# Attention of a two-layer Macaron block on one Trainium2 core: causal scores of four heads as one block in four PSUM banks, with TensorE and VectorE in a new order around it

## The chip, the core and the metric

One core of one Trainium2 chip runs the whole program. Five engines work side by side, each through its own list of instructions in order: TensorE (PE; its weight loads are shown apart as PEld), VectorE (DVE), ScalarE (ACT), GpSimd (POOL) and SyncE (SP), which issues DMA transfers. They meet at semaphores: an instruction raises one when it is done, another waits until it has reached a count. Matmuls write to PSUM, eight banks of 512 float32 per partition; VectorE and ScalarE read them from there. The metric is device time in microseconds (us).

## What is computed

The program is a chain of six stages with residuals: a mixture of experts, a gated slot attention over 16 sequences of 256 tokens, again experts, a feed-forward with looked-up weights, a gated recurrence, and again the feed-forward. The change is in the attention alone. For each head, with T = 256 tokens and M = 64 slots, it computes

```
z   = cumlogsumexp(s, axis=2)
g   = exp(concatenate([z[:, :, :1], z[:, :, :-1]], axis=2) - z)
p   = exp(s - z)
ok  : hk = hk * g_t + k_t p_t^T ;  ok_t = q_t hk        (over time)
pv  = softmax(ok, axis=-1)
ov  : hv = hv * g_t + p_t v_t^T ;  ov_t = pv_t hv       (over time)
o   = rmsnorm(ov) * g_norm_weight * silu(x @ Wg)
out = o @ Wo
```

The kernel does not run the recurrence. With e = exp(s) and Z its running sum, both passes are causal attentions: first masked scores k·q times e, divided by Z; then, with the softmax weights divided by Z, masked scores e·pz times v.

## The kernel before

`attention` works through N = 64 groups of four heads (HQ = 4): 16 sequences (B), four groups each (QPB = 4). A loop `for n in range(N)` is written out by hand once for each engine, and TensorE works on group n and on the projections of group n + 1 in turn. One turn of this loop is called an iteration here. What TensorE does in it are these helpers:

- `value`, `slots`, `query`, `key`, `gate`: projections of the normalised sequence, in three float32r matmuls each (high times high, high times low, low times high). They share the banks psA0 and psA1.
- `turn_stream`: once in four iterations, transposes of the next normalised sequence to psC0. ScalarE (`high_of_stream`) and VectorE (`low_of_stream`) take its high and low part from there to lnT, which all projections of the next sequence read.
- `causal_scores`: for one head, three 128x128 blocks of scores out of a contraction over 64 rows; heads 0 and 2 lie in rows 0 to 63, heads 1 and 3 in rows 64 to 127. `scores_a` makes k·q of group n + 1, `scores_b` makes e·pz of group n. The bank is psB[h % 2], so only two heads fit at once.
- `slots_read` (to psC0), `turn_back` (psC1), `turn_weights` (psC0), `turn_exps` (transposes of e to psC1), `over_j` (scores times v, to psD), `turn_output` (psD), `output`.

VectorE's `masked` multiplies each head's scores with the causal mask on their way to SBUF. Its other large steps are `running_sum` and `invert` (Z and 1/Z), `low_of_output`, `add_output`, `gated_output`, `gate`, `normalise_stream`. The tile `at` (also called `bt`) holds the four masked heads, of both kinds in turn, 384 columns each. The semaphores of these steps are at_ps and bt_ps (a head's scores are in PSUM), at_ok and bt_ok (masked), ok_ps, pzt_ok, et_ps and et_ok (turned exponentials written, and copied), oth_ok and otl_ok (high and low part of the turned output), ln_ok, lnTh_ok and lnTl_ok (sequence normalised; high part; low part).

The order of each engine is that of the code; no scheduler moves anything.

Of the kernel before, what the change touches and what calls it, by code (L numbers as in the profile page):

```python
# [16 lines left out]
ALU = mybir.AluOpType  # L17
# [699 lines left out]
def attention(nc, cst, w, tag, stream_a, stream_b, x_out, indices, looked_up):  # L717
# [10 lines left out]
    with ExitStack() as ctx:  # L728
# [37 lines left out]
        psD = mem.ps("psD", [P, 2, 512])  # L766

# [21 lines left out]
        with nc.Block() as block:  # L789
# [93 lines left out]
            def _(act):  # L883
# [41 lines left out]

                high_of_stream(0)
                value(0, 0)
                exp_s(0)
                value(0, 1)
                query(0)  # L930
                key(0)
# [3 lines left out]
                for n in range(N):  # L935
                    ahead = n + 1 < N
                    if ahead:
                        value(n + 1, 0)
                        exp_s(n + 1)
# [10 lines left out]
                    for t in range(TT):  # L950
                        if t == 0:
                            act.wait_ge(ov_ps, n + 1)
                        else:
                            act.wait_ge(o1_ok, TT * n + 1)
                        nc.scalar.activation(sq[:, t * HQ * DV:(t + 1) * HQ * DV], psD[:, t, :], ACT.Square).then_inc(sq_ok, 1)  # L955
                    if ahead:
                        gate_tanh(n + 1, 0)
                        if (n + 1) % QPB == QPB - 1 and n + 2 < N:
# [5 lines left out]
            def _(dve):  # L964
# [39 lines left out]
                def masked(n, heads, ps_ready, done):  # L1004
                    for h in heads:
                        dve.wait_ge(ps_ready, HQ * n + h + 1)
                        nc.vector.tensor_tensor(out=at[:, h, :], in0=psB[h % 2][:, 0:3 * P],  # L1007
# [37 lines left out]
                masked(0, (0, 1), at_ps, at_ok)  # L1045
                gate(0, 0)
                gate(0, 1)
                masked(0, (2, 3), at_ps, at_ok)
                for n in range(N):
                    b, q = divmod(n, QPB)  # L1050
                    ahead = n + 1 < N
                    dve.wait_ge(ok_ps, n + 1)
                    dve.wait_ge(rz_ok, NH * n + NH)
                    nc.vector.tensor_tensor(out=flat(okn), in0=psC[0], in1=flat(rz[:, :, :]), op=ALU.mult).then_inc(okn_ok, 1)
                    if ahead:
                        clip(n + 1)
# [4 lines left out]
                                            op=ALU.subtract).then_inc(sub_ok, 1)  # L1061
                    dve.wait_ge(pe_ok, n + 1)
# [3 lines left out]
                                                   op0=ALU.mult, op1=ALU.mult).then_inc(es_ok, 1)  # L1066
                    if q == 2 and b + 1 < B:
                        moments_of_stream(b + 1)
                    dve.wait_ge(ezt_ps, n + 1)
                    nc.vector.tensor_tensor(out=flat(pzT[:, :, :]), in0=psC[0], in1=flat(rz[:, :, :]), op=ALU.mult).then_inc(pzt_ok, 1)  # L1070
# [6 lines left out]
                    masked(n, (2, 3), bt_ps, bt_ok)  # L1077
                    if ahead:
# [25 lines left out]
            def _(pe):  # L1104
                ident = cst["ident"][:, :]

                def turn_stream(b):
                    pe.wait_ge(ln_ok, TT * b + TT)
                    if b > 0:
                        pe.wait_ge(pzt_ok, QPB * b - 1)  # L1110
# [831 lines left out]
```

## Time and profile before

| | us |
|---|---|
| median of three runs | 2971.13 (2964.53 to 2974.62) |
| the profiled execution | 2975.17 |
| its span, first to last instruction | 2973.5 |
| attention in it | about 387 to 1934 |
| TensorE busy, attention (390 to 1932) | 1518.0 of 1542 |
| VectorE busy there | 1199.5 |
| ScalarE busy there | 496.5 |
| mean granted clock there | 0.99 |

The span is that of the profiled execution; 1.7 us lie around it. "Busy" for TensorE is the time in which at least one matmul is under way. Since matmuls overlap, what one of them costs is read from the distance of two starts, not from its duration.

### The profile page before, as it was taken

The page shows a single profiled execution, that of the slowest core. Times are in us where ns is not written, and L with a number is a line of the kernel's source. Part 1 is how long each engine was busy: PE and PEld are TensorE (multiplying, and loading weights), DVE is VectorE, ACT ScalarE, POOL GpSimd, SP SyncE. Part 2 cuts the span into 40 slices and gives each one's busy share as a digit, 9 for nine tenths or more (in the row PEclk, how much of TensorE's full clock was granted, in tenths as well). Part 3 has the DMA queues.
Part 4 walks back from the last instruction along what each step waited for, and adds up shares of the span by engine and source line. Part 5 has one row for each costly group of instructions (what it writes and reads, how often), then busy time and mean ns, then how long its engine had stood idle before and what let it go on. Part 6 is the DMA issues. An engine that isn't in the chain of part 4 may idle for free. (4 is left out here: it accounts for less than half of the span.)

```text
span 2973.5 us, 46242 instructions
## 1 busy us (share of the span) xinstructions
PE 2515.5 (85%) x17244; PEld 2143.9 (72%) x17244; DVE 1756.3 (59%) x3538; ACT 890.2 (30%) x1886; POOL 1260.4 (42%) x1258
## 2 busy tenths in 40 slices
PE   6464579999999999999999999863654799796998
PEld 5343468888888888888888888753443688675787
DVE  5322248777777778777778878653222444364543
ACT  6222223333333333333333333252221222231322
POOL 2276724445555444455554444512884211242000
PEclk9988889999999999999999999955997899898999
DMA  6598700000000000000000000065995211111110
GB/s 225 149 239 222 162 18 7 13 12 15 16 5 12 15 15 12 9 12 15 15 5 14 13 15 8 3 213 153 220 215 116 64 46 47 40 57 47 36 33 31
DMA packets 211394, 190.57 MB, mean 64 GB/s; under 512 B 29200, under 2 KB 202224, under 8 KB 210672
## 3 DMA queue, kind: packets, MB, share of 16 engines
q1 hardware_dynamic: 182592, 140.29, 15.6%
q0 software_dynamic: 24576, 37.77, 6.8%
q10 hardware_dynamic: 4016, 9.70, 1.0%
q8 instruction: 134, 2.20, 0.3%
q14 instruction: 76, 0.62, 0.1%
HBM read 121.81 MB, written 65.88 MB: 63 GB/s over the span
## 5 line engine op out<-in xcount | busy, mean ns | idle before, releaser
L874 POOL TENSOR_TENSOR a_orstd<-a_ms,minus_half 128x8 f32<-128x8 f32 x64 | 106.3, 1660 | 636.8 <-DVE a_ms L1034 636.8
L1007 DVE TENSOR_TENSOR a_at<-a_psB,causal 128x384 f32<-128x384 f32 x512 | 260.3, 550 | 100.7 <-PE a_psB L1179 100.7
L854 POOL TENSOR_SCALAR a_pick<-a_index,lut_row 128x258 f32<-128x258 int32 x240 | 278.9, 1162 | 24.4
L601 PE MATMUL e_psX<-ident,e_xg 128*128 128x128 f32 x256 | 62.9, 333 | 193.8 <-DMA e_xg<-rows,slot_tok 193.6
L1027 DVE RECIPROCAL a_rz<-a_rz 128x256 f32<-128x256 f32 x128 | 221.4, 1731 | 0.0
L601 PEld LDWEIGHTS e_psX<-ident,e_xg 128*128 128x128 f32 x256 | 32.2, 161 | 241.0 <-DMA e_xg<-rows,slot_tok 236.5
L694 DVE TENSOR_TENSOR e_hT<-e_psH,e_sil 128x128 f32<-128x128 f32 x128 | 37.3, 291 | 272.9 <-ACT e_sil L662 272.9
L1557 DVE TENSOR_TENSOR f_hs<-f_psU,f_sil 128x512 f32<-128x512 f32 x96 | 66.2, 689 | 219.3 <-PE f_psU L1382 219.2
L857 POOL TENSOR_TENSOR a_found<-a_found,a_pick 128x258 f32<-128x258 f32 x240 | 177.4, 739 | 20.0
L1240 PE MATMUL a_psD<-a_v,a_at 128*128 128x128 f32 x1536 | 181.8, 275 | 0.0
L1240 PEld LDWEIGHTS a_psD<-a_v,a_at 128*128 128x128 f32 x1536 | 176.9, 192 | 0.1
L572 POOL DMA_INDIRECT e_xg<-rows,slot_tok x128 | 129.7, 1014 | 90.1 <-POOLq L69 51.7
L1380 PE MATMUL a_psA<-wo_high,a_oT 128*128 128x256 f32 x512 | 151.3, 296 | 1.5 <-DVE a_oT L987 1.5
L955 ACT ACTIVATE a_sq<-a_psD 128x512 f32<-128x512 f32 x128 | 76.5, 598 | 238.5 <-PE a_psD L1240 225.8
L1498 ACT ACTIVATE f_sil<-f_psG 128x512 f32<-128x512 f32 x96 | 57.4, 597 | 294.6 <-PE f_psG L1382 293.9
L1382 PE MATMUL a_psA<-wo_high,a_oT 128*128 128x256 f32 x512 | 144.5, 282 | 0.0
L1381 PE MATMUL a_psA<-wo_low,a_oT 128*128 128x256 f32 x512 | 144.5, 282 | 0.0
L879 POOL TENSOR_TENSOR a_o<-a_o,a_orstd 128x512 f32<-128x512 f32 x128 | 131.0, 1044 | 5.0
L581 POOL DMA_INDIRECT stream_b<-e_y,slot_tok x64 | 109.6, 1712 | 45.5 <-DVE e_y L687 29.4
L652 ACT ACTIVATE e_xgT<-e_psX 128x256 f32<-128x256 f32 x128 | 49.0, 383 | 259.2 <-PE e_psX L601 258.9
L1380 PE MATMUL f_psY<-wdT,f_hT 128*128 128x256 f32 (+1 forms) x384 | 119.8, 312 | 4.3 <-DVE f_hT L1538 4.3
L1380 PE MATMUL a_psA<-wv_high,a_lnT 128*128 128x512 f32 x256 | 113.9, 445 | 10.9 <-DVE a_lnT L981 10.9
(255 smaller groups left out, 7718.6 us busy)
## 6 DMA issues: line engine op xcount, KB each, us to landing
e_wg<-in_L_ffn_w_gate SPq DMA_DIRECT2D x128, 128.0 KB, 3.5
e_wu<-in_L_ffn_w_up SPq DMA_DIRECT2D x128, 128.0 KB, 3.7
e_wd<-in_L_ffn_w_down SPq DMA_DIRECT2D x128, 128.0 KB, 4.3
rows<-r_row SPq DMA_DIRECT2D x32, 320.0 KB, 3.1
stream_b<-r_zeros SPq DMA_DIRECT2D x22, 384.0 KB, 4.5
stream_a<-r_xt SPq DMA_DIRECT2D x32, 256.0 KB, 4.0
r_xt<-in_L_attn_hidden_states SPq DMA_DIRECT2D x16, 256.0 KB, 4.2
a_xab<-stream_a SPq DMA_DIRECT2D x16, 256.0 KB, 2.7
```

The lines of the kernel that those rows point to most:

```text
L572: pool.indirect_dma_start(out=xg[:, e % U, :], out_offset=None, in_=rows, in_offset=bass.IndirectOffsetOnAxis(ap=slot_tok[:, e:e + 1], axi ...
L581: pool.indirect_dma_start(out=streams[u], out_offset=bass.IndirectOffsetOnAxis(ap=slot_tok[:, e:e + 1], axis=0), in_=y[:, e % W, :], in_of ...
L854: nc.gpsimd.tensor_scalar(pick[:, :, :], index[:, :, :], float(c), w["lut"][:, c:c + 1], ALU.is_equal, ALU.mult).then_inc(picked, 1)
L857: nc.gpsimd.tensor_tensor(out=found[:, :, :], in0=found[:, :, :], in1=pick[:, :, :], op=ALU.add).then_inc(looked, 1)
L874: nc.gpsimd.tensor_tensor(out=flat(orstd[:, :, :]), in0=ms[:, :], in1=cst["minus_half"][:, 0:TT * HQ], op=ALU.pow).then_inc(orstd_ok, 1)
L879: nc.gpsimd.tensor_tensor(out=part, in0=part, in1=orstd[:, :, 2 * a:2 * a + 2].unsqueeze(3).to_broadcast([P, TT, 2, DV]), op=ALU.mult).the ...
L1007: nc.vector.tensor_tensor(out=at[:, h, :], in0=psB[h % 2][:, 0:3 * P], in1=cst["causal"][:, :, :].rearrange("p a i -> p (a i)"), op=ALU.mu ...
L1027: nc.vector.reciprocal(rz[:, a, :], rz[:, a, :]).then_inc(rz_ok, 1)
L1240: mm = nc.tensor.matmul(psD[:, t, h * DV:(h + 1) * DV], bt[:, h, i * P:(i + 1) * P], v[:, n % 2, j, h * DV:(h + 1) * DV], start=(j == 0), ...
L1380: nc.tensor.matmul(out, lhs[0], rhs[0], start=first, stop=False)
L1381: nc.tensor.matmul(out, lhs[0], rhs[1], start=False, stop=False)
L1382: return nc.tensor.matmul(out, lhs[1], rhs[0], start=False, stop=last)
```

## The change

- `score_bank = psB + psC`: head h writes its scores to bank h of four, and `scores_a` and `scores_b` each issue all four heads in one go. `masked` reads the four banks, all four heads in one run, but for the iterations with a new sequence, in which `low_of_stream` stands between heads 1 and 2.
- Since psC0 and psC1 now also hold scores of heads 2 and 3, the waits around them change: `turn_exps` waits for the four masks of `scores_b` (bt_ok), `scores_a` waits ahead of head 2 for lnTl_ok and ahead of head 3 for et_ok, `scores_b` waits for all masks of group n, `slots_read` for at_ok, no longer for pzt_ok.
- TensorE's order: `value(1)` ahead of `turn_back`, `slots` and `key` behind it, `query` behind `turn_weights`, then `turn_output` and the four heads of `scores_b`; `gate(0)` and `turn_exps` behind them; `turn_stream` right behind `over_j`; `gate(1)` ahead of `scores_a`.
- ScalarE: `exp_s` and `key` behind the softmax's exponential; `gate_tanh(0)` between the two squares, which are taken of t = 1 first.
- VectorE: `squares(n - 1)` and `gate(n, 1)` move from the end of one iteration to the start of the next, `clip` goes behind the softmax's subtraction, `gated_output` is done t = 0 first.

```diff
@@ attention
         psD = mem.ps("psD", [P, 2, 512])
+        score_bank = psB + psC
@@ ScalarE
                 def gate_tanh(m, t):
                     if m > 0:
-                        act.wait_ge(o1_ok, TT * m)
+                        act.wait_ge(o1_ok, TT * (m - 1) + t + 1)
...
                     if ahead:
                         value(n + 1, 0)
-                        exp_s(n + 1)
                         value(n + 1, 1)
                     act.wait_ge(sub_ok, n + 1)
                     nc.scalar.activation(ez, ez, ACT.Exp).then_inc(pe_ok, 1)
                     if ahead:
+                        exp_s(n + 1)
+                        key(n + 1)
                         query(n + 1)
@@ VectorE
-                masked(0, (0, 1), at_ps, at_ok)
                 gate(0, 0)
+                masked(0, range(HQ), at_ps, at_ok)
                 gate(0, 1)
-                masked(0, (2, 3), at_ps, at_ok)
...
+                    if n > 0:
+                        squares(n - 1)
                     dve.wait_ge(ok_ps, n + 1)
...
-                    masked(n, (0, 1), bt_ps, bt_ok)
+                    masked(n, range(HQ), bt_ps, bt_ok)
                     if ahead:
                         dve.wait_ge(pzt_ok, n + 1)
                         running_sum(n + 1, 0)
-                    masked(n, (2, 3), bt_ps, bt_ok)
-                    if ahead:
                         running_sum(n + 1, 1)
                         invert(n + 1, 0)
...
+                    gated_output(n, 0)
+                    dve.wait_ge(sq_ok, TT * n + 1)
                     gated_output(n, 1)
-                    dve.wait_ge(sq_ok, TT * n + 1)
-                    gated_output(n, 0)
                     if ahead:
-                        masked(n + 1, (0, 1), at_ps, at_ok)
                         gate(n + 1, 0)
                         if (n + 1) % QPB == QPB - 1 and n + 2 < N:
+                            masked(n + 1, (0, 1), at_ps, at_ok)
                             low_of_stream((n + 1) // QPB + 1)
-                        gate(n + 1, 1)
-                        masked(n + 1, (2, 3), at_ps, at_ok)
-                    squares(n)
+                            masked(n + 1, (2, 3), at_ps, at_ok)
+                        else:
+                            masked(n + 1, range(HQ), at_ps, at_ok)
@@ TensorE
                 def turn_exps(m):
                     pe.wait_ge(em_ok, m + 1)
+                    if m > 0:
+                        pe.wait_ge(bt_ok, HQ * m)
...
-                def scores_a(m, heads):
-                    for h in heads:
-                        if h < 2:
-                            if m > 0:
-                                pe.wait_ge(bt_ok, HQ * m - 1 + h)
-                            pe.wait_ge(k_ok, m + 1)
-                            pe.wait_ge(q_ok, m + 1)
-                        else:
-                            pe.wait_ge(at_ok, HQ * m + h - 1)
+                def scores_a(m):
+                    pe.wait_ge(k_ok, m + 1)
+                    pe.wait_ge(q_ok, m + 1)
+                    if m > 0:
+                        pe.wait_ge(bt_ok, HQ * m)
+                    for h in range(HQ):
+                        if h == 2:
+                            pe.wait_ge(lnTl_ok, min((m + 1) // QPB + 1, B))
+                        if h == 3:
+                            pe.wait_ge(et_ok, m + 1)
                         causal_scores(kT, qT, h, at_ps)
...
                     slots_read(n)
                     if ahead:
-                        slots(n + 1)
+                        value(n + 1, 1)
                     turn_back(n)
                     if ahead:
-                        value(n + 1, 1)
-                        query(n + 1)
+                        slots(n + 1)
+                        key(n + 1)
                     turn_weights(n)
                     if ahead:
-                        turn_exps(n + 1)
+                        query(n + 1)
                     if n > 0:
                         turn_output(n - 1)
-                    if ahead:
-                        key(n + 1)
-                    scores_b(n, (0, 1))
+                    scores_b(n)
                     if ahead:
                         gate(n + 1, 0)
-                    scores_b(n, (2, 3))
+                        turn_exps(n + 1)
...
                     over_j(n)
                     if ahead:
-                        scores_a(n + 1, (0, 1))
                         if (n + 1) % QPB == QPB - 1 and n + 2 < N:
                             turn_stream((n + 1) // QPB + 1)
                         gate(n + 1, 1)
-                        scores_a(n + 1, (2, 3))
+                        scores_a(n + 1)
```

VectorE before, in the middle of an iteration, from the low part of the turned output (L987) over the masks (L1007) and the running sum (L1023) to the gated output (L1017):

```order
1493 L987 TENSOR_TENSOR a_oT<-a_psD,a_oT 128x512 [waits a_oth_ok] x2
1494 L1007 TENSOR_TENSOR a_at<-a_psB,causal 128x384 [waits a_bt_ps] x2
1495 L1023 SCALAR_TENSOR_TENSOR a_rz<-causal,a_psC 128x256 [waits a_et_ps,a_pzt_ok]
1496 L1007 TENSOR_TENSOR a_at<-a_psB,causal 128x384 [waits a_bt_ps] x2
1497 L1023 SCALAR_TENSOR_TENSOR a_rz<-causal,a_psC 128x256 [waits a_et_ps]
1498 L1027 RECIPROCAL a_rz<-a_rz 128x256 [waits a_scan_ok]
1499 L997 TENSOR_TENSOR a_xacc<-a_psA,a_xacc 128x512 [waits a_acc_ok,a_xacc_ok,a_out_ps]
1500 L1027 RECIPROCAL a_rz<-a_rz 128x256 [waits a_scan_ok]
1501 L1017 TENSOR_TENSOR a_o<-a_psD,a_tg 128x512 [waits a_tg_ok,a_ov_ps]
```

The same place now, on VectorE; the lines are those of the changed code:

```order
1507 L992 TENSOR_TENSOR a_oT<-a_psD,a_oT 128x512 [waits a_oth_ok] x2
1508 L1012 TENSOR_TENSOR a_at<-a_psB,causal 128x384 [waits a_bt_ps] x2
1509 L1012 TENSOR_TENSOR a_at<-a_psC,causal 128x384 [waits a_bt_ps] x2
1510 L1028 SCALAR_TENSOR_TENSOR a_rz<-causal,a_psC 128x256 [waits a_et_ps,a_pzt_ok]
1511 L1028 SCALAR_TENSOR_TENSOR a_rz<-causal,a_psC 128x256 [waits a_et_ps]
1512 L1032 RECIPROCAL a_rz<-a_rz 128x256 [waits a_scan_ok]
1513 L1002 TENSOR_TENSOR a_xacc<-a_psA,a_xacc 128x512 [waits a_acc_ok,a_xacc_ok,a_out_ps]
```

The masks of heads 2 and 3, which read psC now, have moved ahead of the first running sum.

TensorE now, behind `turn_output` (L1255), through `scores_b` (L1188, L1189) and `gate(0)` (L1382 to L1384) to `turn_exps` (L1181) and `output`:

```order
3073 L1255 MATMUL a_psD<-ident,a_o 128x128 x3
3074 L1188 MATMUL a_psB<-a_pzT,a_emT 128x256 [waits a_et_ok,a_pzt_ok,a_at_ok]
3075 L1189 MATMUL a_psB<-a_pzT,a_emT 128x128
...
3080 L1188 MATMUL a_psC<-a_pzT,a_emT 128x256
3081 L1189 MATMUL a_psC<-a_pzT,a_emT 128x128
3082 L1382 MATMUL a_psA<-wg_high,a_lnT 128x512 [waits a_q_ok]
...
3088 L1181 MATMUL a_psC<-ident,a_em 128x128 [waits a_bt_ok,a_em_ok]
3089 L1181 MATMUL a_psC<-ident,a_em 128x128 x3
3090 L1382 MATMUL a_psA<-wo_high,a_oT 128x256 [waits a_otl_ok,a_k_ok]
```

Before, `turn_exps` stood ahead of `turn_output` and waited for em_ok alone; it now stands behind the scores and `gate(0)`, and waits for their masks too.

VectorE before, in an iteration with a new sequence, from its normalising (L976) over the masks (L1007) to the low part (L981):

```order
1357 L976 TENSOR_SCALAR a_xab<-a_xab,a_mv,a_rstd 128x256 [waits a_rstd_ok]
...
1360 L1017 TENSOR_TENSOR a_o<-a_psD,a_tg 128x512 [waits a_sq_ok]
1361 L1007 TENSOR_TENSOR a_at<-a_psB,causal 128x384 [waits a_at_ps] x2
1362 L1013 SCALAR_TENSOR_TENSOR a_tg<-a_tg,a_psA 128x512 [waits a_th_ok]
1363 L981 TENSOR_TENSOR a_lnT<-a_psC,a_lnT 128x512 [waits a_lnTh_ok]
1364 L1013 SCALAR_TENSOR_TENSOR a_tg<-a_tg,a_psA 128x512 [waits a_th_ok]
```

And now:

```order
1394 L1018 SCALAR_TENSOR_TENSOR a_tg<-a_tg,a_psA 128x512 [waits a_th_ok]
1395 L1012 TENSOR_TENSOR a_at<-a_psB,causal 128x384 [waits a_at_ps] x2
1396 L986 TENSOR_TENSOR a_lnT<-a_psC,a_lnT 128x512 [waits a_lnTh_ok]
1397 L1012 TENSOR_TENSOR a_at<-a_psC,causal 128x384 [waits a_at_ps] x2
1398 L1036 TENSOR_REDUCE a_ss<-a_sq 128x8 [waits a_sq_ok]
```

In this list the masks of heads 0 and 1 stand ahead of the low part as before, but the scores that they wait for come behind `gate(1)` on TensorE now, and the gate step between the two is gone ahead of them.

## Rows read from the trace of the kernel before

**Rows 1.** The page's head.
```profile
span 2973.5 us, 46242 instructions
```

**Rows 2.** Busy time by window, the attention: stretch, length, engines, clock, DMA share, GB/s.
```profile
390.00:1932.00 1542.00, 1518.04 (x11821) 1324.87 (x11822) 1199.50 (x1897) 496.48 (x848) 751.95 (x746) 0.99 0.04 11
```

**Rows 3.** Waits of PE in 390 to 1932: engine, line, releaser, total us, times, longest.
```profile
PE a_psA L1380 <- DVE a_lnT L981: 10.9, 16, 1.4
```

**Rows 4.** Timeline (start, length, engine, line, operation): slots_read, at three iterations' start.
```profile
1001.08 1.53 PE L1212 MATMUL a_psC<-a_at,a_em 128*64 128x128 f32 x24
...
1024.59 1.53 PE L1212 MATMUL a_psC<-a_at,a_em 128*64 128x128 f32 x24
...
1049.18 0.44 PE L1212 MATMUL a_psC<-a_at,a_em 128*64 128x128 f32 x4
```

**Rows 5.** Timeline of PE: two heads' scores between over_j and gate(1).
```profile
1019.25 0.50 PE L1240 MATMUL a_psD<-a_v,a_at 128*128 128x128 f32 x3
1019.67 0.71 PE L1178 MATMUL a_psB<-a_qT,a_kT 64*128 64x256 f32 x4
1020.21 0.39 PE L1179 MATMUL a_psB<-a_qT,a_kT 64*128 64x128 f32 x4
1020.53 0.50 PE L1380 MATMUL a_psA<-wg_high,a_lnT 128*128 128x512 f32 x1
1020.87 0.39 PE L1381 MATMUL a_psA<-wg_low,a_lnT 128*128 128x512 f32 x1
1021.10 0.40 PE L1382 MATMUL a_psA<-wg_high,a_lnT 128*128 128x512 f32 x1
```

**Rows 6.** Timeline, PE, ACT and DVE, from the query's end to the first masks.
```profile
1007.23 0.28 PE L1382 MATMUL a_psA<-a_lnT,wq_low 128*128 128x256 f32 x1
...
1007.55 0.60 ACT L885 ACTIVATE a_qT<-a_psA 128x512 f32<-128x512 f32 x1 [0.31 <-PE a_psA L1382]
...
1008.23 1.04 PE L1249 MATMUL a_psD<-ident,a_o 128*128 128x128 f32 x8
...
1008.87 1.09 ACT L885 ACTIVATE a_oT<-a_psD 128x512 fp32r<-128x512 f32 x2 [0.72 <-PE a_psD L1249]
...
1009.50 1.29 DVE L987 TENSOR_TENSOR a_oT<-a_psD,a_oT 128x512 fp32r<-128x512 f32 x2 [0.73 <-ACT a_oT L885]
...
1010.62 0.71 PE L1178 MATMUL a_psB<-a_pzT,a_emT 64*128 64x256 f32 x4
...
1011.58 1.02 DVE L1007 TENSOR_TENSOR a_at<-a_psB,causal 128x384 f32<-128x384 f32 x2 [0.79 <-PE a_psB L1179]
```

**Rows 7.** Timeline of DVE and PE, from the second running sum to the normalising of a sequence.
```profile
1038.48 0.68 DVE L1023 TENSOR_TENSOR_SCAN a_rz<-causal,a_psC 128x256 f32<-128x256 f32 x1
1039.08 1.73 DVE L1027 RECIPROCAL a_rz<-a_rz 128x256 f32<-128x256 f32 x1
...
1041.27 1.74 DVE L1027 RECIPROCAL a_rz<-a_rz 128x256 f32<-128x256 f32 x1
1042.92 0.64 DVE L976 TENSOR_SCALAR a_xab<-a_xab,a_mv,a_rstd 128x256 f32<-128x256 f32 x2
...
1037.68 0.28 PE L1381 MATMUL a_psA<-wo_low,a_oT 128*128 128x256 f32 x1
...
1040.41 2.84 PE L1240 MATMUL a_psD<-a_v,a_at 128*128 128x128 f32 x24
```

**Rows 8.** Timeline, PE and DVE, from turn_stream to the next sequence's first projection.
```profile
1044.04 0.66 PE L1113 MATMUL a_psC<-ident,a_xab 128*128 128x128 f32 x4
1044.45 0.48 PE L1380 MATMUL a_psA<-wg_high,a_lnT 128*128 128x512 f32 x1
...
1046.04 0.71 PE L1178 MATMUL a_psB<-a_qT,a_kT 64*128 64x256 f32 x4
...
1046.84 0.69 DVE L981 TENSOR_TENSOR a_lnT<-a_psC,a_lnT 128x512 fp32r<-128x512 f32 x1 [0.56 <-ACT a_lnT L885]
...
1047.58 0.50 PE L1380 MATMUL a_psA<-wv_high,a_lnT 128*128 128x512 f32 x1 [0.61 <-DVE a_lnT L981]
```

More of the change, by code:

```diff
@@ L924, in high_of_output, with squares_of @@
                         copy(oT[:, 0, 2 * a:2 * a + 2, :].rearrange("p a t -> p (a t)"), psD[:, a, :], oth_ok)
+                def squares_of(n, t):
+                    if t == 1:
+                        act.wait_ge(ov_ps, n + 1)
+                    else:
+                        act.wait_ge(o1_ok, TT * n + 1)
+                    nc.scalar.activation(sq[:, t * HQ * DV:(t + 1) * HQ * DV], psD[:, t, :], ACT.Square).then_inc(sq_ok, 1)
                 high_of_stream(0)
                 value(0, 0)
+                value(0, 1)
                 exp_s(0)
-                value(0, 1)
+                key(0)
                 query(0)
-                key(0)
                 turned_exps(0)
@@ L947, in _ @@
                     if ahead:
-                        key(n + 1)
                         turned_exps(n + 1)
-                    for t in range(TT):
-                        if t == 0:
-                            act.wait_ge(ov_ps, n + 1)
-                        else:
-                            act.wait_ge(o1_ok, TT * n + 1)
-                        nc.scalar.activation(sq[:, t * HQ * DV:(t + 1) * HQ * DV], psD[:, t, :], ACT.Square).then_inc(sq_ok, 1)
+                    squares_of(n, 1)
                     if ahead:
                         gate_tanh(n + 1, 0)
+                    squares_of(n, 0)
+                    if ahead:
                         if (n + 1) % QPB == QPB - 1 and n + 2 < N:
@@ L1006, in masked @@
                         dve.wait_ge(ps_ready, HQ * n + h + 1)
-                        nc.vector.tensor_tensor(out=at[:, h, :], in0=psB[h % 2][:, 0:3 * P],
+                        nc.vector.tensor_tensor(out=at[:, h, :], in0=score_bank[h][:, 0:3 * P],
                                                 in1=cst["causal"][:, :, :].rearrange("p a i -> p (a i)"), op=ALU.mult).then_inc(done, 1)
@@ L1054, in _ @@
                     nc.vector.tensor_tensor(out=flat(okn), in0=psC[0], in1=flat(rz[:, :, :]), op=ALU.mult).then_inc(okn_ok, 1)
-                    if ahead:
-                        clip(n + 1)
+                    if n > 0:
+                        gate(n, 1)
                     dve.wait_ge(okb_ps, n + 1)
@@ L1061, in _ @@
                                             op=ALU.subtract).then_inc(sub_ok, 1)
+                    if ahead:
+                        clip(n + 1)
                     dve.wait_ge(pe_ok, n + 1)
@@ L1066, in _ @@
                                                    op0=ALU.mult, op1=ALU.mult).then_inc(es_ok, 1)
+                    dve.wait_ge(ezt_ps, n + 1)
+                    nc.vector.tensor_tensor(out=flat(pzT[:, :, :]), in0=psC[0], in1=flat(rz[:, :, :]), op=ALU.mult).then_inc(pzt_ok, 1)
                     if q == 2 and b + 1 < B:
                         moments_of_stream(b + 1)
-                    dve.wait_ge(ezt_ps, n + 1)
-                    nc.vector.tensor_tensor(out=flat(pzT[:, :, :]), in0=psC[0], in1=flat(rz[:, :, :]), op=ALU.mult).then_inc(pzt_ok, 1)
                     if n > 0:
                         low_of_output(n - 1)
-                    masked(n, (0, 1), bt_ps, bt_ok)
+                    masked(n, range(HQ), bt_ps, bt_ok)
                     if ahead:
@@ L1109, in turn_stream @@
                     if b > 0:
[L1110 removed]
+                        pe.wait_ge(bt_ok, HQ * (QPB * b - 2) + 3)
                     for t in range(TT):
@@ L1177, in causal_scores @@
                     a, r = h // 2, (h % 2) * DK
-                    nc.tensor.matmul(psB[h % 2][:, 0:2 * P], lhs[r:r + DK, a, 0:P], rhs[r:r + DK, a, 0:T], start=True, stop=True)
-                    nc.tensor.matmul(psB[h % 2][:, 2 * P:3 * P], lhs[r:r + DK, a, P:T], rhs[r:r + DK, a, P:T],
+                    bank = score_bank[h]
+                    nc.tensor.matmul(bank[:, 0:2 * P], lhs[r:r + DK, a, 0:P], rhs[r:r + DK, a, 0:T], start=True, stop=True)
+                    nc.tensor.matmul(bank[:, 2 * P:3 * P], lhs[r:r + DK, a, P:T], rhs[r:r + DK, a, P:T],
@@ L1191, in scores_a, with scores_b @@
                         causal_scores(kT, qT, h, at_ps)
-                def scores_b(n, heads):
+                def scores_b(n):
+                    pe.wait_ge(at_ok, HQ * n + HQ)
                     pe.wait_ge(pzt_ok, n + 1)
                     pe.wait_ge(et_ok, n + 1)
-                    for h in heads:
-                        if h < 2:
-                            pe.wait_ge(at_ok, HQ * n + h + 3)
-                        else:
-                            pe.wait_ge(bt_ok, HQ * n + h - 1)
+                    for h in range(HQ):
@@ L1217, in turn_back @@
                     pe.wait_ge(okn_ok, n + 1)
-                    pe.wait_ge(et_ok, n + 1)
+                    pe.wait_ge(at_ok, HQ * n + HQ)
                     for t in range(TT):
@@ L1263, in _ @@
                 value(0, 0)
+                value(0, 1)
                 slots(0)
-                value(0, 1)
+                key(0)
                 query(0)
-                key(0)
+                gate(0, 0)
                 turn_exps(0)
-                gate(0, 0)
-                scores_a(0, (0, 1))
                 gate(0, 1)
-                scores_a(0, (2, 3))
+                scores_a(0)
                 for n in range(N):
```

9 lines of the change are left out of this document (3 added, 6 removed).

## The prediction

> **What bounds the kernel now.** I read the page's head, then the busy time by window: attention fills 1542 of 2973.5 us, TensorE is busy in 1518 of it and VectorE in 1199.5, at a granted clock of 0.99, which is the 2.4 GHz level [rows 1, 2]. The change touches nothing outside. Next the waits of TensorE in that stretch: the largest is 10.9 us, in 16 pieces, on VectorE's low part of a new sequence [rows 3]. So TensorE's list sets the end, and what a change is worth is read from the distances of its starts. An ordinary iteration takes 1024.59 - 1001.08 = 23.51 us, one with a new sequence 1049.18 - 1024.59 = 24.59 [rows 4]. I take 48 of the first kind and 15 of the second. A step saved on TensorE's list shortens an iteration by itself only as long as VectorE and ScalarE still arrive in time; that is the question here.
>
> **What the joined heads save.** The timeline shows what a block of two heads costs between other matmuls [rows 5]. Three matmuls of over_j in 0.50 us, one alone 0.28, are 0.11 apart, so the last one starts at 1019.47. From there to the gate's second matmul (1020.87) is 1.40 us. Without friction it would be: 0.11; two passes of 256 columns for both heads together, which run side by side, 2 x 0.22; two of 128 columns, 2 x 0.11; one gate matmul, 0.23. That is 1.00. The remaining 0.40 is the price of leaving the full array for the half array of 64 rows and coming back: about 0.1 at each edge, and 0.1 each for the first matmul behind either edge. Before, an iteration has four such blocks; two of them go: 2 x 0.40 = 0.80 us.
> The new junction, from heads 0 and 1 to heads 2 and 3 within a block, is in no row. Its bounds are nothing and the full 0.40. The nearest row is the block itself: four L1178 and four L1179 follow in 0.86 us although two heads in different halves of the array take part [rows 5], so changing the half costs nothing there; I take nothing. The Trainium skill, TensorEngine Tiling (Array Packing), Key Properties, says that a change of tiling mode drains TensorE, while a change of tile alone does not; by that rule the junction is free too, and by the full price the sum would be that of the second rival below.
> Other blocks that are moved (value 1, slots, key, query, turn_weights, turn_exps) are all of the full array, so their edges stay free; turn_exps becomes an island of its own, between query's matmuls and TensorE's transposes no such edge is to be seen, as eight of turn_output follow in 1.04 us [rows 6]. slots_read keeps its two edges. These cost nothing either way. No DMA is moved, and the POOL and SP lists stay.
>
> **What the new wait of turn_exps costs.** It may write psC1 only when VectorE has masked head 3, and VectorE comes late to the masks, because low_of_output stands ahead of them and waits for ScalarE, which waits for turn_output. Count from turn_output's start on TensorE.
> The chain on the other engines: ScalarE starts a copy 0.32 after query's last matmul starts (1007.23, 1007.55), and that matmul starts 0.12 ahead of turn_output now, so the copy of query starts at 0.20. A copy follows the one ahead of it after 1.09 - 0.60 = 0.49, so the first copy of oT starts at 0.69 (its data, at 0.64, is there) and ends at 1.29. VectorE starts 0.03 later, at 1.32; its two steps last 1.29 in all, to 2.61. The masks start 0.09 before that end, as back-to-back steps do, at 2.52; two last 1.02, so four last 1.02 + 0.93 = 1.95, to 4.47. All scores are in PSUM by then: the first pair is seen 0.96 after a block's start [rows 6]. TensorE goes on 0.05 after VectorE's end (1046.84 + 0.69 to 1047.58 [rows 8]): 4.52.
> TensorE's own way: eight transposes 0.87; edge 0.09; first pair of heads 0.32 + 0.22 + 0.11 + 0.11; second pair 0.22 + 0.22 + 0.11 + 0.22 with the edge out; gate(0), 0.34 for its first matmul and five more of 0.23 to 0.24, 1.17 [rows 5]. Sum 4.00.
> So TensorE waits about 0.54 us in each iteration. I take 0.56, since the roundings in the chain go that way. Ordinary iteration: 23.51 - 0.80 + 0.56 = 23.27, a gain of 0.24. A cheaper or dearer block changes both sides of this wait, so of the two joined blocks only the one in scores_a, 0.40, really leaves the path; the other buys time in which TensorE stands still.
> Behind turn_exps are queued output, over_j and gate(1); VectorE's running sums start 0.64 after turn_exps, as ScalarE did behind turn_output [rows 6]. From there each running sum takes 0.60, the two inversions with add_output between them 2.19 and 1.65 [rows 7]: VectorE is free 0.64 + 1.20 + 2.19 + 1.65 = 5.68 after turn_exps' start. TensorE has over_j's last scores there later than that: 0.44, output 2.85, over_j 2.77 less the edge's 0.09 [rows 7], so it ends at 5.97. No wait in an ordinary iteration. The masks of scores_a end about 3 us behind its block's start, and value(0) and half of slots_read lie between: free as well.
>
> **The iteration with a new sequence.** turn_stream now stands right behind over_j, at 5.97 after turn_exps. Normalising ends at 5.68 + 0.64 = 6.32, and TensorE goes on at 6.37: a wait of 0.40. The transposes themselves are 0.41 (1044.04 to 1044.45), as before. Then scores_a starts 2.00 after turn_stream (1044.04 to 1046.04 [rows 8]). Head 2 may not be written before the low part is taken from psC0. VectorE starts its masks 0.96 behind scores_a's start, at 2.96; it has heads 0 and 1 ahead of low_of_stream, 0.93, so that starts at 3.89 and ends at 4.58; TensorE goes on at 4.63. By itself it would be at 2.00 + 0.76 = 2.76. Wait 1.87, and 0.10 for the pair that starts anew. Sum of the extra: 0.40 + 0.41 + 1.87 + 0.10 = 2.78, where it was 24.59 - 23.51 = 1.08. Such an iteration takes 23.27 + 2.78 = 26.05 us, 1.46 more than before.
> Today low_of_stream starts at 2.80 (1046.84), as soon as ScalarE is done, and delays value(0) by 0.61 [rows 8]. The change keeps the two masks in front of it but brings their scores later, behind gate(1). That is the loss.
>
> **The sum.** 48 x -0.24 = -11.5; 15 x +1.46 = +21.9; together +10.4 us. The start and the last iteration I take as unchanged: at the start two waits are exchanged for others, at the end no projections cover anything, and either could be up to 3 us either way. The profiled execution, 2975.2 us (span 2973.5 and 1.7 around it), would become 2985.6. It lies 4.0 above the median of the three runs, 2971.1; from there it is 2981.5, and I say 2982.
>
> **The rivals.**
> 1. The waits do not come: the saving stays whole. If only turn_exps runs through, 48 x -0.80 + 15 x (2.78 - 1.08 - 0.80) = -24.9, 2946; if nothing waits at all, 63 x -0.80 = -50, 2921. For it speaks that VectorE has slack over the iteration, 1199.5 of 1542 us; against it, the chain of four measured steps is longer than TensorE's way by half a microsecond. It decides if the chain falls under 4.00. 13%.
> 2. Slower by more: the junction between the pairs costs its full 0.40. In scores_b the wait covers it, in scores_a it does not: 62 x 0.40 = +25, 3007. It decides from about 0.05 per junction, and would show as a second gap inside the block. For it speaks that no row shows four heads in a run; against it, the seamless halves. 15%.
> 3. The stream's wait is small, since VectorE is through with the masks of heads 0 and 1 when ScalarE's high part comes, so that low_of_stream starts at 2.80 and the wait of 1.87 falls by 1.09: 15 x -1.09 = -16 on the forecast, 2966. Against it: the masks can't start before 2.96 here. 12%.
>
> **How the numbers follow.** The forecast's own case, 2975 to 2992, has 60%. The uncertainty inside it is 0.1 us in either kind of iteration's wait, 5 us and 2 us, and 3 us for the two ends. The range leaves out rival 1 and the outer edge of rival 2: 2957 to 3008. A measurement of this kernel can tell about 0.3%, 8.9 us, from no change, that is over 2980 or under 2962. Over 2980 lie a little more than half of the forecast's case and rival 2: 0.60 x 0.60 + 0.15 = 0.51. Under 2962 lies rival 1, 0.13. Between them 0.36.
>
> **What would show it.** Right: the distance of two starts of slots_read is 23.2 to 23.4 in ordinary iterations and near 26.0 in every fourth; TensorE's waits name the masks ahead of turn_exps, about 63 times 0.5 us, and the low part ahead of head 2, 15 times 1.9; the normalising ahead of turn_stream, 15 times 0.4; eight L1188 and eight L1189 of a block follow without a gap in about 1.6 us. Wrong: a wait of turn_exps under 0.2 (rival 1), a gap in the middle of the block (rival 2), a stream iteration under 25.2 (rival 3), or a wait at a place that I called free: slots_read on the masks, turn_back on the softmax's first step, or over_j.

## The result and the profile after

| | before | changed |
|---|---|---|
| median, us | 2969.37 (2964.53 to 2974.62, 4 runs) | 3001.25 (2997.34 to 3002.98, 4 runs) |
| ratio to before | | 1.0107 [1.009, 1.0124] |
| profiled execution, us | 2975.17 | 3002.16 |
| attention in it, first to last matmul, us | 1546.8 | 1576.4 |
| the rest of the span, us | 1426.6 | 1424.0 |

The kernel is about 1.1% slower. That is the side I had forecast, and inside the range (the forecast was 2982), but the forecast move was +10.4 us and the profiled executions differ by 27.0: 29.6 more in the attention and 2.6 less outside it, where nothing was changed. So the question is where the other 19.2 us of the attention come from.

The page of the changed kernel: its head, and TensorE's granted clock in forty slices (in tenths of full speed, 9 is 0.90 or more). At this grain, 75 us a slice, the attention shows nothing but nines:

```profile
span 3000.4 us, 46114 instructions
...
PEclk8597889999999999999999999955897899997999
```

Busy time by window over the attention (stretch, length, PE, PEld, DVE, ACT and POOL with their counts, granted clock, DMA share, GB/s), the answer to [rows 2]:

```profile
390.00:1960.00 1570.00, 1500.95 (x11816) 1320.76 (x11817) 1218.93 (x1896) 485.01 (x848) 752.90 (x746) 0.99 0.04 11
```

TensorE idles in 69 us of 1570, where it idled in 24 of 1542 [rows 2]. Its longest waits in the attention (engine, line, releaser, total us, times, longest), to be held against [rows 3], whose largest was 10.9 us:

```profile
PE a_psC L1120 <- DVE a_xab L981: 31.7, 16, 26.8
PE a_psC L1188 <- DVE a_lnT L986: 25.5, 15, 1.7
PE a_psC L1181 <- DVE a_at L1012: 22.9, 62, 0.4
```

These are the three new waits. The first is `turn_stream`'s on the normalising: 26.8 of it is the very start of the attention (as before), the other fifteen make 4.9, 0.33 each. The second is head 2 on the low part of the new sequence: 1.70 each. The third is `turn_exps` on the masks: 62 times 0.37. All stand where the prediction put them.

These are idle times. The forecast counted in distances of starts, and such a distance is longer, since it also holds the time in which the matmul ahead is still running. In distances the waits are these. The last gate matmul and `turn_exps` are 0.77 apart where two gate matmuls are 0.23 apart: 0.53 from the starts before rounding (forecast 0.54, taken as 0.56). The last matmul of `over_j` and `turn_stream` are 0.60 apart where two of `over_j` are 0.11 apart: 0.49 (forecast 0.40). Head 2 starts 2.63 behind head 0, where it would come 0.76 behind it without a wait: 1.87 (forecast 1.87). The rows for the last two are further down.

Starts of `slots_read`, the answer to [rows 4]:

```profile
746.49 1.20 PE L1218 MATMUL a_psC<-a_at,a_em 128*64 128x128 f32 x18
...
773.72 2.13 PE L1218 MATMUL a_psC<-a_at,a_em 128*64 128x128 f32 x24
...
797.73 1.53 PE L1218 MATMUL a_psC<-a_at,a_em 128*64 128x128 f32 x24
...
992.35 1.53 PE L1218 MATMUL a_psC<-a_at,a_em 128*64 128x128 f32 x24
...
1015.77 0.44 PE L1218 MATMUL a_psC<-a_at,a_em 128*64 128x128 f32 x4
```

The last two are an ordinary iteration: 1015.77 - 992.35 = 23.42 us, where it was 23.51. Nine of the fifteen iterations with a new sequence take 26.27 to 26.30. The first two rows are one of the six others: 773.72 - 746.49 = 27.23, and the iteration behind it takes 24.01. In that pair the same 24 matmuls of `slots_read` are busy for 2.13 us instead of 1.53. No term of the prediction has that. Four windows say what it is (columns as above):

```profile
760.00:771.00 11.00, 8.98 (x73) 7.99 (x71) 9.15 (x13) 3.37 (x6) 0.79 (x2) 1.00 0.01 1
770.40:771.50 1.10, 1.10 (x9) 0.91 (x10) 0.23 (x1) 0.00 (x0) 0.00 (x0) 1.00 0.00 0
771.20:774.60 3.40, 3.40 (x16) 2.41 (x16) 2.31 (x4) 0.60 (x1) 0.91 (x1) 0.55 0.00 0
775.00:790.00 15.00, 14.63 (x121) 13.24 (x118) 10.27 (x17) 4.64 (x8) 10.04 (x11) 1.00 0.09 19
```

The granted clock is 1.00 until 771.5, then 0.55 over the 3.4 us window, which is the lower level, 1.2 GHz, in nearly all of it, then 1.00 again. What stood right ahead is the wait of head 2, in the timeline of PE, ACT and DVE (start, length, engine, line, operation, idle before and who ended it), against [rows 8]:

```profile
764.32 1.06 PE L1246 MATMUL a_psD<-a_v,a_at 128*128 128x128 f32 x8
765.70 0.65 PE L1120 MATMUL a_psC<-ident,a_xab 128*128 128x128 f32 x4 [0.32 <-DVE a_xab L981]
...
767.68 0.71 PE L1188 MATMUL a_psB<-a_qT,a_kT 64*128 64x256 f32 x4
767.85 0.60 ACT L886 ACTIVATE a_lnT<-a_psC 128x512 fp32r<-128x512 f32 x1 [0.49 <-PE a_psA L1384]
768.22 0.40 PE L1189 MATMUL a_psB<-a_qT,a_kT 64*128 64x128 f32 x4
...
768.64 1.02 DVE L1012 TENSOR_TENSOR a_at<-a_psB,causal 128x384 f32<-128x384 f32 x2 [1.04 <-PE a_psB L1189]
769.58 0.68 DVE L986 TENSOR_TENSOR a_lnT<-a_psC,a_lnT 128x512 fp32r<-128x512 f32 x1
770.31 0.71 PE L1188 MATMUL a_psC<-a_qT,a_kT 64*128 64x256 f32 x4 [1.70 <-DVE a_lnT L986]
```

The order is the forecast's: scores of heads 0 and 1 at 767.68, ScalarE's high part done at 768.45, but VectorE only comes to `low_of_stream` at 769.58, behind two masks, and TensorE stands for 1.70 us. (The last matmul of `over_j` starts at 764.32 + 1.06 - 0.28 = 765.10.) The clock is still 1.00 when TensorE goes on at 770.31, and falls only after 771.5, some 1.2 us into the work behind the stall. In the attention's steady part there are six such stretches of half clock, each behind such a wait, every 194.6 us; in the trace of before none lay between 431 and 1908. The Trainium skill, TensorE: Matmul & The Clock Gate, The HAM clock gate, names the same two levels, 1.2 and 2.4 GHz, and says that activity releases the throttle. The trace agrees: TensorE is busy in 3.40 of the 3.40 us at the lower level, and the clock is 1.00 behind them.

**Where the 29.6 us are.** From the distances of all iterations of both traces:

| part | forecast | measured | miss |
|---|---|---|---|
| ordinary iterations (48 forecast, 45 steady ones) | 48 x -0.24 = -11.5 | 45 x -0.08 = -3.6 | +7.9 |
| iterations with a new sequence, at full clock | 15 x +1.46 = +21.9 | 15 x +1.67 = +25.1 | +3.2 |
| half clock: 6.2 in six iterations, 3.0 in those behind | none | +9.2 | +9.2 |
| start, first, second and last iteration, end | 0 | -1.1 | -1.1 |
| sum | +10.4 | +29.6 | +19.2 |

The clock's line is the excess of the six (27.18 to 27.45) over 26.28 and of the six behind them (23.78 to 24.07) over 23.43. The line of the two ends holds some clock too: before, there was a half-clock stretch of 3.4 us at 428 and one at 1909, which the changed kernel does not have.

**The ordinary iteration.** Timeline of PE, ACT and DVE around the second scores, against [rows 6]:

```profile
1000.47 1.03 PE L1255 MATMUL a_psD<-ident,a_o 128*128 128x128 f32 x8
1000.67 0.60 ACT L886 ACTIVATE a_qT<-a_psA 128x512 f32<-128x512 f32 x1 [1.27 <-PE a_psA L1384]
1001.16 1.08 ACT L886 ACTIVATE a_oT<-a_psD 128x512 fp32r<-128x512 f32 x2
1001.43 0.71 PE L1188 MATMUL a_psB<-a_pzT,a_emT 64*128 64x256 f32 x4
1001.79 1.29 DVE L992 TENSOR_TENSOR a_oT<-a_psD,a_oT 128x512 fp32r<-128x512 f32 x2 [1.85 <-ACT a_oT L886]
1001.97 0.40 PE L1189 MATMUL a_psB<-a_pzT,a_emT 64*128 64x128 f32 x4
1002.19 0.70 PE L1188 MATMUL a_psC<-a_pzT,a_emT 64*128 64x256 f32 x4
1002.62 0.49 PE L1189 MATMUL a_psC<-a_pzT,a_emT 64*128 64x128 f32 x4
1002.99 1.01 DVE L1012 TENSOR_TENSOR a_at<-a_psB,causal 128x384 f32<-128x384 f32 x2
1003.04 0.50 PE L1382 MATMUL a_psA<-wg_high,a_lnT 128*128 128x512 f32 x1
...
1003.92 1.01 DVE L1012 TENSOR_TENSOR a_at<-a_psC,causal 128x384 f32<-128x384 f32 x2
...
1005.08 0.63 PE L1181 MATMUL a_psC<-ident,a_em 128*128 128x128 f32 x4 [0.37 <-DVE a_at L1012]
```

Count from `turn_output`'s start, 1000.47. Query's copy at 0.20, the first copy of the output at 0.69, VectorE's low part at 1.32, its masks at 2.52, their end at 4.46: the forecast had 0.20, 0.69, 1.32, 2.52 and 4.47. Two things are off. `turn_exps` follows the masks' end after 0.15 us, not 0.05, so the chain is 4.61 instead of 4.52 (4.56 with the wait rounded up to 0.56, as the forecast did). And the block takes 1003.04 - 1001.43 = 1.61 us, not 1.53: the junction between the pairs of heads costs 0.08, not nothing. In the first pair the 256-column matmuls of the two heads start 0.01 apart, side by side; the later ones of the second pair start 0.11 apart, one behind the other. In scores_b the wait covers the 0.08; in scores_a it is paid.

### The profile page after: what moved, and what is told of

Its sections match the earlier page's. It is cut to its first block and busy times, and to the rows that moved or that the text cites. A ratio compares the mean times of both kernels' runs of the same rounds, so it can differ in the third digit from the quotient of the medians.

```text
span 3000.4 us, 46114 instructions
## 1 busy us (share of the span) xinstructions
PE 2499.5 (83%) x17244; PEld 2140.0 (71%) x17244; DVE 1776.2 (59%) x3538; ACT 879.3 (29%) x1886; POOL 1264.7 (42%) x1258
## 5 line engine op out<-in xcount | busy, mean ns | idle before, releaser
L886 ACT ACTIVATE a_v<-a_psA 128x512 f32<-128x512 f32 x128 | 76.6, 598 | 341.8 <-PE a_psA L1384 341.8
L1382 PE MATMUL a_psA<-wo_high,a_oT 128*128 128x256 f32 x512 | 150.2, 293 | 1.5 <-DVE a_oT L992 1.5
L1012 DVE TENSOR_TENSOR a_at<-a_psB,causal 128x384 f32<-128x384 f32 x256 | 130.2, 551 | 26.9 <-PE a_psB L1189 26.9
L992 DVE TENSOR_TENSOR a_oT<-a_psD,a_oT 128x512 fp32r<-128x512 f32 x128 | 82.6, 687 | 105.2 <-ACT a_oT L886 105.2
L1384 PE MATMUL a_psA<-wo_high,a_oT 128*128 128x256 f32 x512 | 144.4, 282 | 0.0
L1012 DVE TENSOR_TENSOR a_at<-a_psC,causal 128x384 f32<-128x384 f32 x256 | 129.8, 549 | 15.1 <-PE a_psC L1189 15.1
```

What stands on the lines that cost most here:

```text
L1012: nc.vector.tensor_tensor(out=at[:, h, :], in0=score_bank[h][:, 0:3 * P], in1=cst["causal"][:, :, :].rearrange("p a i -> p (a i)"), op=ALU ...
L1382: nc.tensor.matmul(out, lhs[0], rhs[0], start=first, stop=False)
L1384: return nc.tensor.matmul(out, lhs[1], rhs[0], start=False, stop=last)
```

## Experiments

**Theory A:** the loss is the two masks ahead of `low_of_stream` on VectorE; the stall behind them is 1.7 us, and in part of the cases lowers the clock. **Theory B:** it is the joined block itself (the price of four heads in a run, or psC now being shared), so that it stays whatever VectorE's order is. A second question is the clock: whether TensorE's idling lowers it, or something else that this program does there. Kernels e1, e2, e3 and e5 ran on one chip beside one series of runs of before (median 2973.76), e4 and e6 on another chip beside another series (2970.98); each ratio is to the series beside it. All are edits of the changed kernel.

### e1_low_first: the low part ahead of all masks

```diff
                         if (n + 1) % QPB == QPB - 1 and n + 2 < N:
-                            masked(n + 1, (0, 1), at_ps, at_ok)
                             low_of_stream((n + 1) // QPB + 1)
-                            masked(n + 1, (2, 3), at_ps, at_ok)
+                            masked(n + 1, range(HQ), at_ps, at_ok)
```

> The changed kernel, but in iterations with a new sequence VectorE takes the low part ahead of the masks of heads 0 and 1. Theory A (the two masks hold the low part, 0.93 us and the time until their scores arrive, and TensorE's idle stretch ahead of head 2, 1.70 us in the trace, is also what lets the clock fall to half for 3.4 us in six of the fifteen): the low part starts 1.1 us earlier, TensorE's wait falls to 0.6 or 0.8 us, such an iteration from 26.28 to about 25.2, 15 x 1.1 = 16 us; and the half-clock stretches go, another 9 us: 3001 - 25 = 2976. Theory B (ScalarE's high part or the clock by itself sets the time): the wait stays above 1.4 us and the time within 5 us of 3001. If only the wait shrinks and the clock still falls: 2985.

Measured: 2971.64 us, ratio to before 0.9999 [0.9984, 1.0013]. The wait ahead of head 2, and VectorE's and TensorE's rows around it:

```profile
PE a_psC L1187 <- DVE a_lnT L986: 9.4, 15, 0.9
```
```profile
1043.21 0.71 PE L1187 MATMUL a_psB<-a_qT,a_kT 64*128 64x256 f32 x4
...
1044.01 0.69 DVE L986 TENSOR_TENSOR a_lnT<-a_psC,a_lnT 128x512 fp32r<-128x512 f32 x1 [0.90 <-ACT a_lnT L886]
...
1044.75 0.71 PE L1187 MATMUL a_psC<-a_qT,a_kT 64*128 64x256 f32 x4 [0.61 <-DVE a_lnT L986]
```

An iteration with a new sequence takes 25.18, 1.10 less, and no stretch of half clock is left. The attention went from 1576.4 to 1550.5 us: 15 x -1.10 = -16.5 and the clock's -9.2 make -25.7 of the -25.9. One step moved on VectorE gives back nearly the whole loss (the attention of before took 1546.8), with the joined blocks and the shared banks in place. Theory B falls as the cause of the loss.

### e2_output_early: the chain to turn_exps started earlier

```diff
@@ ScalarE
-                        query(n + 1)
                     if n > 0:
                         high_of_output(n - 1)
                     if ahead:
+                        query(n + 1)
                         turned_exps(n + 1)
@@ TensorE
                     turn_weights(n)
-                    if ahead:
-                        query(n + 1)
                     if n > 0:
                         turn_output(n - 1)
+                    if ahead:
+                        query(n + 1)
                     scores_b(n)
```

> The changed kernel, but turn_output stands ahead of query on TensorE, and the copies of oT ahead of query's copy on ScalarE, so that VectorE is through with low_of_output when the scores arrive. Theory A (turn_exps waits because low_of_output makes VectorE late for the four masks): the masks start 0.96 after the block instead of 1.55, the wait of turn_exps, 0.53 us per iteration, goes, ordinary iterations fall from 23.43 to about 22.9 and all others by as much: 62 x 0.55 = 34 us, 2967. Theory B (four masks of 1.95 us behind a block of 1.6 us are too long by themselves, or the wait goes over to another place, such as turn_output on POOL or over_j): ordinary iterations stay at 23.3 to 23.4, the time at 2995 to 3001.

Measured: 2969.07 us, ratio 0.9992 [0.9971, 1.0014]. The wait of `turn_exps` is gone from the list, and an ordinary iteration takes 22.83, 0.60 less than with the change, 0.67 less than before. Without a wait both junctions are paid, so the joined heads should save 0.80 - 2 x 0.08 = 0.64 (an estimate). The stall ahead of head 2 is untouched:

```profile
PE a_psC L1188 <- DVE a_lnT L986: 25.5, 15, 1.7
```
```profile
1517.00:1521.00 4.00, 3.53 (x13) 2.79 (x14) 2.42 (x4) 0.00 (x0) 0.00 (x0) 0.58 0.02 4
```

Ten of the fifteen iterations with a new sequence now have a stretch like the one in the window, at 0.58 of the clock, and take 26.62 to 27.28 where the others take 25.71 or 25.72. So this half of the repair is real, but what it gains over before is used up by the other stall and the clock behind it.

### e3_both: both edits

> Both edits together. Theory A, that the two waits are independent of each other and of the four-head block: 3001 - 25 - 34 = 2942 us, ordinary iterations 22.9, those with a new sequence 24.6 to 24.7. Theory B, that removing one only uncovers the other or a third wait: 2960 or more.

Measured: 2936.54 us, ratio 0.9891 [0.9865, 0.9918], faster than before and than the change.

```profile
979.91 1.53 PE L1217 MATMUL a_psC<-a_at,a_em 128*64 128x128 f32 x24
...
1002.74 1.53 PE L1217 MATMUL a_psC<-a_at,a_em 128*64 128x128 f32 x24
...
1027.37 1.53 PE L1217 MATMUL a_psC<-a_at,a_em 128*64 128x128 f32 x24
```

Ordinary 22.83 us, with a new sequence 24.63, no half clock. The two stalls are separate causes, and together they hid what the change saves.

### e5_busy: the stall filled with work that nobody needs

The kernel is the changed one, with twelve transposes of the identity into a free half of psA between heads 1 and 2 in iterations with a new sequence. They have no use but to keep TensorE at work.

```diff
                         if h == 2:
+                            if m % QPB == QPB - 1 and m + 1 < N:
+                                pe.wait_ge(tg_ok, TT * (m + 1) - 1)
+                                for _ in range(12):
+                                    nc.tensor.transpose(psA[(m + 1) % 2][:, 0:P], ident, ident)
                             pe.wait_ge(lnTl_ok, min((m + 1) // QPB + 1, B))
```

> The changed kernel, with twelve transposes of the identity, to a bank that nothing reads until it is overwritten, put between heads 1 and 2 in iterations with a new sequence: about 1.3 us of work and 0.3 us of edges inside a wait of 1.87 us. The output does not depend on them. Theory A (the clock falls because TensorE stands still there): the six half-clock stretches of 3.4 us inside attention go, iterations with a new sequence are all 26.3, none 27.2 with a 24.0 behind it, and the time falls by 6 x 1.5 = 9 us, 2992. Theory B (the falls have another cause, the load of the array for instance): six or so stretches stay and the time is 3001 or slightly more.

Measured: 2987.92 us, ratio 1.0055 [1.0028, 1.0082].

```profile
1055.18 1.53 PE L1202 MATMUL a_psA<-ident 128*128 128x128 f32 x12
...
1056.95 0.71 PE L1188 MATMUL a_psC<-a_qT,a_kT 64*128 64x256 f32 x4 [0.24 <-DVE a_lnT L986]
```

All fifteen iterations take 26.25 to 26.27 and none has half clock. Head 2 still starts when the low part is done, so nothing became earlier; only the idling is gone, and with it the clock's loss. The attention is 1564.6 us, 11.8 less than with the change, of which the table above gives 9.2 to the clock. The twelve transposes leave 0.24 us of idle time in place of 1.70, at the same point of the same program. The changed kernel's fifteen stalls gave six stretches of half clock, these fifteen give none. TensorE's idling is what lowers the clock here.

### e4_split_a: the block of scores_a cut in two again

```diff
-                def scores_a(m):
+                def scores_a(m, heads=range(HQ)):
...
-                    for h in range(HQ):
+                    for h in heads:
...
                     over_j(n)
                     if ahead:
+                        scores_a(n + 1, (0, 1))
                         if (n + 1) % QPB == QPB - 1 and n + 2 < N:
                             turn_stream((n + 1) // QPB + 1)
                         gate(n + 1, 1)
-                        scores_a(n + 1)
+                        scores_a(n + 1, (2, 3))
```

> The changed kernel with one joined block cut again: heads 0 and 1 of scores_a stand right behind over_j (in iterations with a new sequence ahead of turn_stream), heads 2 and 3 behind gate(1), as before the change. Nothing waits there, so this measures what joining the heads saves on the path. Theory A (each separate block costs 0.40 us of edges, the joint inside the block 0.08): ordinary iterations go from 23.43 to 23.75, 48 x 0.32 = +15 us; in the other fifteen the masks of heads 0 and 1 are done before the low part, which then starts as soon as ScalarE has the high part, so the wait ahead of head 2 falls by about 1.1 us and the half-clock stretches go: 15 x (0.3 - 1.1) = -12 us and -9 us. Together 2995. Theory B (edges cost little, and the gain of the change was never in them): ordinary iterations stay within 0.1 us of 23.43, the time near 2980.

Measured: 2994.53 us, ratio 1.0079 [1.0057, 1.01]. Two readings. The ordinary iteration takes 23.70 to 23.73, 0.30 more than with the change: a block of two heads costs 0.40 in edges less the 0.08 of the junction, 0.32, as expected. The iteration with a new sequence takes 25.73, only 0.55 less, where 0.8 was expected:

```profile
1048.43 0.71 PE L1188 MATMUL a_psB<-a_qT,a_kT 64*128 64x256 f32 x4
...
1052.08 0.69 DVE L986 TENSOR_TENSOR a_lnT<-a_psC,a_lnT 128x512 fp32r<-128x512 f32 x1 [0.44 <-ACT a_lnT L886]
...
1052.92 0.71 PE L1188 MATMUL a_psC<-a_qT,a_kT 64*128 64x256 f32 x4 [1.56 <-DVE a_lnT L986]
```

The masks of heads 0 and 1 are done early here, and `low_of_stream` starts as soon as ScalarE's copy is ready. But TensorE arrives at head 2 earlier too, with only gate(1) ahead of it, and still stands 1.56 us. I had expected the stall to shrink by the time that VectorE saves, and had not moved TensorE's own arrival. Fifteen stalls remain, and only one of them has a stretch of half clock behind it (an iteration of 27.11 us). That one is also the longest, 1.84 us, since VectorE waits 0.69 us for ScalarE there, not 0.44; the other fourteen are 1.56 or 1.57:

```profile
PE a_psC L1188 <- DVE a_lnT L986: 23.7, 15, 1.8
```
```profile
1731.34 0.71 PE L1188 MATMUL a_psC<-a_qT,a_kT 64*128 64x256 f32 x4 [1.84 <-DVE a_lnT L986]
```
```profile
1732.40:1735.80 3.40, 3.40 (x14) 2.36 (x15) 2.17 (x4) 0.60 (x1) 1.11 (x1) 0.50 0.02 5
```

So a stall of 1.56 us was not followed by half clock in any of 14 cases, one of 1.70 in 16 of 30 (the changed kernel and e2).

### e6_norm_early: e3, and the normalising ahead of the second inversion

```diff
                         add_output(n - 1, (n + 1) % 2)
-                    if ahead:
-                        invert(n + 1, 1)
                     if q == 2 and b + 1 < B:
                         normalise_stream(b + 1)
+                    if ahead:
+                        invert(n + 1, 1)
```

> Both edits of the run before, low part first and turn_output early, and in addition VectorE normalises the new sequence ahead of the second inversion, not behind it. Theory A (turn_stream's wait of 0.33 us is for the normalising alone, and gated_output has slack): iterations with a new sequence fall from 24.63 to 24.3, 15 x 0.33 = 5 us, 2932. Theory B (the two steps only push the inversion and gated_output back, and the next wait takes the place): no change, 2937, iterations with a new sequence at 24.6.

Measured: 2927.48 us, ratio 0.9855 [0.9835, 0.9876], the fastest version.

```profile
PE a_psC L1119 <- DVE a_xab L981: 27.3, 1, 27.3
PE a_psC L1187 <- DVE a_lnT L986: 9.5, 15, 0.9
```

`turn_stream` waits only at the very start of the attention now. The iteration with a new sequence takes 24.06, 0.57 less than in e3, more than the 0.33 of the idle rows. The rows of e3, then of e6, around `turn_stream` show why:

```profile
1020.54 0.50 PE L1245 MATMUL a_psD<-a_v,a_at 128*128 128x128 f32 x3
1021.37 0.66 PE L1119 MATMUL a_psC<-ident,a_xab 128*128 128x128 f32 x4 [0.34 <-DVE a_xab L981]
1021.79 0.48 PE L1381 MATMUL a_psA<-wg_high,a_lnT 128*128 128x512 f32 x1
```
```profile
1028.20 0.50 PE L1245 MATMUL a_psD<-a_v,a_at 128*128 128x128 f32 x3
1028.54 0.60 PE L1119 MATMUL a_psC<-ident,a_xab 128*128 128x128 f32 x4
1028.89 0.48 PE L1381 MATMUL a_psA<-wg_high,a_lnT 128*128 128x512 f32 x1
```

From the start of the three `over_j` matmuls to `turn_stream` it is 0.83 in e3 and 0.34 in e6, 0.49 less, and from there to gate(1) 0.42 and 0.35, 0.07 less, since the transposes no longer start anew behind a wait. That is 0.56 of the 0.57.

## Why the prediction was right and where it failed

The mechanism of the loss was forecast; two terms of the sum failed. One is the clock, which has no term in it and cost 9.2 us. The other is the ordinary iteration, put at -0.24 us each and measured at -0.08, which cost 7.9 us; half of that is the junction that was taken as nothing.

- **What bounds the kernel: right.** Every change of time showed as a distance between TensorE's starts, and each stall as its wait.
- **The wait of turn_exps: right.** 0.53 against 0.54 to 0.56, and e2 took it away with an earlier start of the chain that the prediction named.
- **The iteration with a new sequence: right in its mechanism.** Head 2 waits 1.87 in distances of starts, as forecast, `turn_stream` 0.49 against 0.40, and e1 shows that the masks in front of `low_of_stream` make the difference. The iteration came to 26.28 against 26.05; 0.16 of the 0.23 is the ordinary iteration's miss, and the 0.09 of `turn_stream` is more than the rest. Against before it is +1.67 where +1.46 was forecast, 3.2 us over fifteen.
- **The clock: wrong by silence, the largest miss, 9.2 us.** The prediction read 0.99 as given and summed the stall as lost time alone. It had no term for the clock behind a stall of 1.7 us. e5 shows that the idling lowers the clock, and in e1, with stalls of 0.6 to 0.9 us, it stays up.
- **The inner junction, "I take nothing": wrong as a size.** It costs 0.08 us in scores_a. I had read the seamless four matmuls of one pair as a measure of going from one pair to the next. The Trainium skill, TensorEngine Tiling (Array Packing), Key Properties, says that a change of tiling mode drains TensorE, and not a change of tile alone. The trace agrees in kind, with 0.08 against 0.40 for leaving the mode and coming back, but 0.08 is not nothing. With 0.05 more in the chain to `turn_exps` and 0.03 for its first transposes, which start anew behind the wait, this is the 0.16 by which the ordinary iteration (23.43) misses 23.27. As that saving was itself only 0.24, two thirds of it went, 7.9 us. This is rival 2 at a fifth of its price. By the prediction's own words it decides from about 0.05 per junction, so rival 2 came in part.
- **Start and end, 0 ± 3: -1.1 in sum**, out of pieces of +4.5 (up to the first `slots_read`), -2.3, -0.7, +0.8 and -3.5.
- **Rivals 1 and 3** did not come; e2 and e1 show what rival 1 would have needed (an earlier chain) and what rival 3 would have needed (the low part in front).

The profiled executions differ by 27.0, the medians by 31.9. The profiled execution of before was 5.8 us above its median, that of after 0.9; the 4.9 between them are not in the traces.

## What to carry to other kernels

Joining small blocks saves their edges only if the engine that empties the new buffers is not late. So, for each new wait on a shared buffer, list what is queued ahead of its releaser on that engine; here the place of one step in VectorE's order decided between 3001 and 2972 us. A stall of TensorE of about the length seen here, 1.7 us, in an otherwise dense stretch should be priced with a possible stretch of half clock behind it, some 1.5 us here (9.2 / 6), and not by its own length alone. And where a step moves earlier on one engine, move the arrival of the engine that waits for it too: in e4 both came earlier, and the stall stayed. Where the saving is small against its parts (0.24 out of 0.80 and 0.56), an error of 0.1 in any of them changes most of it: give such a term a range as wide as itself.

## What the runs showed of the hardware

TensorE's granted clock fell to half for 3.4 us behind some stalls in the steady part of the attention. By the length of the stall, in the one profiled execution of each kernel:

| TensorE idle ahead of head 2, us | kernels | stalls | with half clock behind |
|---|---|---|---|
| 0.24 (filled) | e5 | 15 | 0 |
| 0.61 to 0.89 | e1, e3, e6 | 45 | 0 |
| 1.56 to 1.57 | e4 | 14 | 0 |
| 1.70 | changed kernel, e2 | 30 | 16 (6 and 10) |
| 1.84 | e4 | 1 | 1 |

The lower level began 0.1 to 1.3 us after TensorE had gone back to work.

In the changed kernel the stretches come with every second new sequence, 194.6 us apart, up to 1550, and then not at all, although the last three stalls are as long. What sets which of the 1.70 us stalls is hit was not tried and stays open, and so does why `turn_exps` starts 0.15 us behind the masks when `turn_stream` and head 2 start 0.05 behind what they wait for. The table is no threshold: e4 differs from the others in what TensorE does ahead of the stall, too.
